# Cross-attention and a quantised feed-forward layer on eight cores: a new order on all engines, with the inverse sums repeated along rows by GpSimd

## The chip, the cores and the metric

One Trainium2 chip, all 8 cores, one batch element each. The time is the device time of the slowest core in microseconds. Every core runs the same program on its own element; nothing passes between cores.

## What is computed

The reference, cut to one layer. The context is 1500 x 128, the rows 56 x 128; there are 16 heads of 64, and one key and one value ("null") shared by all heads stand in front of the context's.

```python
def attention(x, context, Wq, Wkv, Wo, g_in, g_out, null_kv):   # x: 56 x 128, context: 1500 x 128
    q = (stable_layernorm(x, g_in) @ Wq) * 64 ** -0.5            # 16 heads of 64
    k, v = jnp.split(context @ Wkv, 2, axis=-1)                  # null key and value put in front
    attn = softmax(q @ k.T)                                      # per head, 56 x 1501
    return stable_layernorm((attn @ v) @ Wo, g_out)

x = x + attention(layernorm(x), ctx, ...)
y = layernorm(x)
h = silu(bitlinear(y, w_gate)) * bitlinear(y, w_up)              # 512 wide; rows to 8 bits, weights to -1, 0, 1
x = x + bitlinear(h, w_down)
```

## The kernel before, in words

Keys and values are never formed. Each head's queries are multiplied by its key weights (`queries`, `key_queries`), which gives 16 x 56 = 896 rows of 128 numbers, `qk`: seven row tiles of 128. `score_tile(t)` multiplies a tile by the transposed context, in three banks of 512 keys (`BANKS`), as three products of high and low parts (`qk_hi`, `qk_lo`, `ctxT_hi`, `ctxT_lo`) into three PSUM banks; even tiles use banks 0 to 2 of `scores`, odd ones 3 to 5. The last bank also takes the null key's score.

On each tile follow, in this order: `maximum` and `row_maximum` on VectorE (one reduction over 1501 numbers from tile 2 on, one for each bank before), `exp` on ScalarE with the row sum beside it, and the split of `probs` into 16-bit halves. `first_high_parts` on ScalarE casts banks 0 and 1, `last_high_part` on VectorE bank 2; `low_part` subtracts, for bank 1 on VectorE, for banks 0 and 2 on GpSimd (tile 0: GpSimd bank 2 only). SyncE sends each bank of both halves through a DMA transpose into `pT` (`transposed`, L345), tile by tile and bank by bank in one queue, 18 in all; before each it waits for the halves, and `halves` has three buffers. Tile 6 is not sent that way: TensorE turns it (`turn`), ScalarE and VectorE write its halves (`turned_high`, `turned_low`).

`context_sum(t)` multiplies the transposed probabilities by the context (`ctx_parts`, high and low), 36 matmuls of 128 columns into `attn`. `drain_attn(t)` on VectorE scales the result by the context's scale and by the inverse row sums, which must lie along the free dimension: `invert_sums` on VectorE makes a column, `repeat_inverses` on ScalarE repeats it over 128 columns into `inv_rows`, `spread_sums` on TensorE transposes that, `copy_spread` on ScalarE copies it to SBUF. Then `values_of(g)` multiplies by the value weights for the heads of a group, `copy_values` copies them, `project(g)` multiplies by `Wo`; `o_filled` says that the projection is complete. The null value goes its own way: `null_output` (TensorE) and `copy_null_output`; `null_probability` (GpSimd), a transpose in `spread_sums`, `copy_nulls`, and two small DMAs of SyncE's (L366, L368) that stand behind all transposes in its queue.

The context's scale is found on the way: `sum_squares` on ScalarE, `square_total` on TensorE, `context_square` on VectorE, `context_root` on GpSimd, then `high_context` (GpSimd, three pieces) and `low_context` (VectorE, three pieces). The feed-forward weights are rounded by `sum_weights`, `weight_total`, `weight_scales`, `round_weights` (GpSimd, two operations for each of three weights) and one operation on VectorE (L794). From L801 on VectorE carries the norms and the feed-forward layer; matmuls of ones (`keep_warm`) fill TensorE's waits there.

Each engine's order is written out by hand: the blocks at the end of `sync`, `gpsimd`, `scalar`, `vector` and `tensor`. Instructions of an engine start in that order; waits are on semaphores.

## Time and profile before

| | |
|---|---|
| median of 3 runs | 74.01 us (73.64 to 74.3) |
| profiled execution | 73.77 us; span of its slowest core, core 2, 72.2 us |
| spans of the eight cores | 70.8 to 72.2 us |
| TensorE matmul, weight load | 59.9 us (83%), 49.3 us (68%) |
| VectorE, ScalarE, GpSimd | 47.9 us (66%), 33.5 us (46%), 27.3 us (38%) |

The time is a little longer than the span, which runs from a core's first to its last instruction. Busy shares are averages over stages with different limits. A number in brackets behind a row is the idle time of the engine just before that instruction, with what ended it. PE is TensorE, DVE VectorE, ACT ScalarE, POOL GpSimd, SP SyncE; L676 is line 676 of the kernel.

### The profile page before, as it was taken

What the parts mean: (1) busy time and instruction counts of PE and PEld (TensorE: products, weight loads), DVE (VectorE), ACT (ScalarE), POOL (GpSimd) and SP (SyncE); (2) the same over time, 40 slices, a digit from 0 to 9 for tenths busy, and PEclk for the clock granted to TensorE, in tenths of its full rate; (3) what the DMA queues carried; (4) which work ended last, traced back from release to release, by engine and by line L of the source; (5) the groups of instructions that cost most, each with busy time, mean ns of one, the idle gap of its engine ahead of it and who ended that gap; (6) DMA issues with size and microseconds to landing.
All of it is one profiled execution on the core that took longest, in us unless ns stands there. A gap on an engine that the chain in (4) does not pass through costs nothing.

```text
span 72.2 us, 1866 instructions; the slowest of 8 cores (70.8 to 72.2 us)
## 1 busy us (share of the span) xinstructions
PE 59.9 (83%) x554; PEld 49.3 (68%) x554; DVE 47.9 (66%) x122; ACT 33.5 (46%) x70; POOL 27.3 (38%) x40
## 2 busy tenths in 40 slices
PE   1999879999399879985998699689899999919650
PEld 1774657788387778866967589469789968707430
DVE  0341394588879999999899657866701268866840
ACT  2500361644999696048982881598131073004010
POOL 3430000006804997927677544251198202130000
PEclk9999999999999999999999999999999999999999
DMA  0689999989205972999909999909960000000000
GB/s 0 142 166 265 336 267 290 361 285 323 105 0 115 173 147 47 174 187 178 79 10 281 199 178 194 170 2 194 184 129 16 7 0 0 0 0 0 0 9 16
DMA packets 20570, 9.44 MB, mean 131 GB/s; under 512 B 19233, under 2 KB 19408, under 8 KB 20560
## 3 DMA queue, kind: packets, MB, share of 16 engines
q1 hardware_dynamic: 20560, 9.32, 65.4%
q8 instruction: 5, 0.08, 0.7%
q14 instruction: 5, 0.04, 0.2%
HBM read 4.56 MB, written 0.03 MB: 64 GB/s over the span
## 4 chain that ended last, share of the span: by engine, by line
PE 33%; DMA 18%; DVE 12%; SPq 10%; ACT 9%; issue 8%; POOL 5%; DVEq 1%; ACTq 0%; POOLq 0%
DMA ctxT<-in_ctxT 9%; SPq L345 9%; DMA pT<-halves 8%; ACT probs L479 5%; PE scores L925 4%; PE scores L1043 3%; PE scores L926 3%; PE scores L927 3%; PE attn L1007 3%; ACT halves L490 3%; DVE part_neg L645 2%; POOL halves L404 2%; PE attn L1009 2%; PE attn L1008 2%; PE scores L940 2%
## 5 line engine op out<-in xcount | busy, mean ns | idle before, releaser
L404 POOL TENSOR_TENSOR halves<-probs,halves 128x512 f16<-128x512 f32 x11 | 14.7, 1334 | 11.0 <-DVE halves L676 8.9
L1007 PE MATMUL attn<-pT,ctx_parts 128*128 128x128 f16 x72 | 12.6, 219 | 2.8 <-DMA pT<-halves 1.1
L479 ACT ACTIVATE probs<-scores,neg_max 128x1501 f32<-128x1501 f32 (+2 forms) x11 | 11.6, 1057 | 5.6 <-DVE neg_max L656 4.1
L885 PE MATMUL attn<-ones 128*128 128x256 bf16 x80 | 12.1, 318 | 1.5 <-DVE ones L727 1.5
L645 DVE TENSOR_REDUCE part_neg<-scores 128x1 f32<-128x1501 f32 (+2 forms) x11 | 12.4, 1145 | 1.3 <-PE scores L930 1.3
L1009 PE MATMUL attn<-pT,ctx_parts 128*128 128x128 f16 x72 | 12.6, 219 | 0.0
L1008 PE MATMUL attn<-pT,ctx_parts 128*128 128x128 f16 x72 | 12.6, 219 | 0.0
L885 PEld LDWEIGHTS attn<-ones 128*128 128x128 bf16 x80 | 8.7, 113 | 3.9 <-issue 1.9
L1007 PEld LDWEIGHTS attn<-pT,ctx_parts 128*128 128x128 f16 x72 | 7.0, 98 | 3.9 <-issue 3.9
L925 PE MATMUL scores<-ctxT_hi,qk_hi 128*128 128x512 f32 (+1 forms) x21 | 9.0, 428 | 0.7 <-DVE qk_lo L624 0.5
L926 PE MATMUL scores<-ctxT_lo,qk_hi 128*128 128x512 f32 (+1 forms) x21 | 8.2, 389 | 0.0
L927 PE MATMUL scores<-ctxT_hi,qk_lo 128*128 128x512 f32 (+1 forms) x21 | 8.1, 388 | 0.0
L1008 PEld LDWEIGHTS attn<-pT,ctx_parts 128*128 128x128 f16 x72 | 7.0, 98 | 0.0
L1009 PEld LDWEIGHTS attn<-pT,ctx_parts 128*128 128x128 f16 x72 | 7.0, 98 | 0.0
L490 ACT CAST halves<-probs 128x1024 f16<-128x1024 f32 x6 | 6.3, 1046 | 0.8 <-ACT probs L479 0.6
L925 PEld LDWEIGHTS scores<-ctxT_hi,qk_hi 128*128 128x128 f32 x21 | 4.0, 189 | 1.8 <-issue 1.1
L385 POOL TENSOR_TENSOR ctx_scale<-ctx_square,minus_half 128x1 f32<-128x1 f32 x1 | 0.6, 565 | 11.8 <-DVE ctx_square L633 11.8
L685 DVE TENSOR_TENSOR halves<-probs,halves 128x512 f16<-128x512 f32 x7 | 4.8, 683 | 0.4 <-ACT halves L490 0.4
L381 POOL TENSOR_TENSOR rstd<-var_eps,minus_half 56x1 f32<-56x1 f32 x3 | 1.7, 553 | 8.0 <-DVE var_eps L813 4.5
L710 DVE SCALAR_TENSOR_TENSOR attnT<-attn,inv_ctx,spread 128x128 f32<-128x128 f32 x6 | 2.0, 340 | 3.8 <-PE attn L1009 3.8
L927 PEld LDWEIGHTS scores<-ctxT_hi,qk_lo 128*128 128x128 f32 x21 | 3.9, 188 | 0.8
L926 PEld LDWEIGHTS scores<-ctxT_lo,qk_hi 128*128 128x128 f32 x21 | 4.0, 189 | 0.5
(155 smaller groups left out, 111.9 us busy)
## 6 DMA issues: line engine op xcount, KB each, us to landing
ctx<-in_ctx SPq DMA_DIRECT2D x1, 768.0 KB, 10.6
ffn<-in_ffn SPq DMA_DIRECT2D x1, 768.0 KB, 14.0
wo_nulls<-in_wo SPq DMA_DIRECT2D x1, 528.0 KB, 12.6
ctxT<-in_ctxT SPq DMA_DIRECT2D x1, 512.0 KB, 6.7
wqk<-in_wqk SPq DMA_DIRECT2D x1, 512.0 KB, 7.9
wv<-in_wv SPq DMA_DIRECT2D x1, 512.0 KB, 11.2
head<-in_wqk SPq DMA_DIRECT2D x1, 288.0 KB, 3.8
pT<-halves SPq DMA_TRANSPOSE x18, 3.5
```

The source lines that it names most:

```text
L345: sp.dma_start_transpose(pT[:, b, :, :, rows_of(t)].rearrange("p h c n -> p (h c) n"), halves[:, i, b, :, :].rearrange("p h n -> p (h n)") ...
L404: pool.tensor_tensor(halves[:, i, b, 1, :], probs[:, t % PROBS, b * BANK:(b + 1) * BANK], halves[:, i, b, 0, :], ALU.subtract).then_inc(lo ...
L479: nc.scalar.activation(probs[:, t % PROBS, b0 * BANK:c1], score_span(t, (b0, b1)), ACT.Exp, bias=neg_max[:, t:t + 1], accum_out=part_sum[: ...
L490: nc.scalar.copy(halves[:, i, 0:BANKS - 1, 0, :], probs[:, t % PROBS, 0:(BANKS - 1) * BANK].rearrange("p (b n) -> p b n", n=BANK)).then_in ...
L645: dve.tensor_reduce(part_neg[:, t, n:n + 1], score_span(t, (b0, b1)), AX.X, ALU.max, negate=True).then_inc(maxima_found, 1)
L885: nc.tensor.matmul(bank[:, 0:2 * P], warm[:, 0:P], warm, start=True, stop=True)
L925: nc.tensor.matmul(dst, qk_hi[:, rows], ctxT_hi[:, keys], start=True, stop=False)
L926: nc.tensor.matmul(dst, qk_hi[:, rows], ctxT_lo[:, keys], start=False, stop=False)
L927: last = nc.tensor.matmul(dst, qk_lo[:, rows], ctxT_hi[:, keys], start=False, stop=True)
L1007: nc.tensor.matmul(dst, ctx_parts[:, 0, c, :], pT[:, b, 0, i, rows], start=(c == 0), stop=False)
L1008: nc.tensor.matmul(dst, ctx_parts[:, 0, c, :], pT[:, b, 1, i, rows], start=False, stop=False)
L1009: last = nc.tensor.matmul(dst, ctx_parts[:, 1, c, :], pT[:, b, 0, i, rows], start=False, stop=(c == CHUNKS - 1))
```

## The change

It moves work between engines and within their orders; SyncE's block is the same.

- `last_high_part` goes from VectorE to ScalarE, `repeat_inverses` from ScalarE to GpSimd (a `tensor_scalar` product of `ones` with the column). GpSimd makes all three high contexts before its first low part.
- `square_total` goes up behind the first bank of score tile 1, `context_square` behind the second maximum of tile 0. A bank of score tile 2 goes before `key_queries(2)`. `null_output` goes up to before score tile 3, into `attn` in place of `side`. `low_context(0)` goes up to before `low_part(0, 0)`, `drain_attn(0)` to before `low_part(2, 1)`.
- The context sums run in the order 0, 1, 2, 3, 4, 6, 5 (`SUMS`, `PLACE`). The first three go to `attn`, then `scores[3]` and `attn` take turns. The first two banks of sum 4 go between the turnings of tile 6. The groups of values are other pairs of heads to match.
- The rounding of the weights is clipped first and rounded after on GpSimd, and ScalarE takes the rounding constant off (`whole_weights`, three operations), in place of one operation on VectorE. The feed-forward scales are made earlier on VectorE.

The diff, cut to its core:

```diff
+SUMS = tuple(range(TILES - 2)) + (TILES - 1, TILES - 2)
+PLACE = tuple(SUMS.index(t) for t in range(TILES))
+
+GROUPS = (((0, 1), 2), ((2, 3), 4), ((4, 7), 6), ((5, 6), 7))
...
-        attn_bank = [attn[:]] * (TILES - 1) + [scores[:, 3]]
+        attn_bank = [attn[:]] * 3 + [scores[:, 3], attn[:]] * 2
...
+            def repeat_inverses(t):
+                pool.wait_ge(inv_ready, t + 1)
+                pool.tensor_scalar(inv_rows[:, t, :], ones[:], inv_sum[:, t:t + 1], 1.0, ALU.mult, ALU.mult
+                                   ).then_inc(inv_rows_ready, 1)
...
-            high_context(0)
-            high_context(1)
+            for n in range(BANKS):
+                high_context(n)
             for t in range(TILES):
                 for b in POOL_BANKS[t]:
                     low_part(t, b)
-                if t == 0:
-                    high_context(2)
                 null_probability(t)
+                repeat_inverses(t)
...
+            def last_high_part(t):
+                i = t % HALVES
+                act.wait_ge(pads_cleared, 1)
+                act.wait_ge(exp_done, exps(t, BANKS - 1))
+                if t >= HALVES:
+                    act.wait_ge(pT_landed[i][BANKS - 1], 16 * landings(t - HALVES))
+                nc.scalar.copy(halves[:, i, BANKS - 1, 0, :], probs[:, t % PROBS, (BANKS - 1) * BANK:]
+                               ).then_inc(hi_ready, 1)
...
+            def whole_weights(k):
+                act.wait_ge(weights_rounded, k + 1)
+                nc.scalar.activation(ffn_q[:, k, :], ffn[:, k, :], ACT.Copy, bias=-ROUND).then_inc(weights_ready, 1)
...
             exp(1, 0)
+            last_high_part(0)
             first_high_parts(1)
             high_queries(3)
-            repeat_inverses(0)
+            copy_null_output()
+            last_high_part(1)
             for t in range(2, TILES - 1):
                 exp(t, 0)
                 first_high_parts(t)
-                repeat_inverses(t - 1)
+                last_high_part(t)
                 copy_spread(t - 2)
...
-                dve.tensor_tensor(low_neg[:, t:t + 1], part_neg[:, t, 0:1], part_neg[:, t, 1:2], ALU.min
+                dve.tensor_scalar(low_neg[:, t:t + 1], part_neg[:, t, 0:1], part_neg[:, t, 1:2], None, ALU.min
...
-            maxima(0)
+            maximum(0, 0)
+            maximum(0, 1)
+            low_maximum(0)
             context_square()
+            maximum(0, 2)
+            row_maximum(0)
...
+            low_context(0)
             low_part(0, 0)
             high_queries(2)
             low_queries(2)
             low_part(0, 1)
-            last_high_part(0)
             sum_rows(0)
             invert_sums(0)
             maxima(2)
-            low_context(0)
             low_context(1)
             low_queries(3)
-            last_high_part(1)
             low_part(1, 1)
...
             for t in range(2, TILES - 1):
-                last_high_part(t)
+                if t == 2:
+                    drain_attn(0)
                 low_part(t, 1)
                 invert_sums(t)
-                drain_attn(t - 2)
+                if t > 2:
+                    drain_attn(t - 2)
...
-            score_tile(1, (0, 1))
+            score_tile(1, (0,))
             square_total()
-            score_tile(1, (2,))
+            score_tile(1, (1, 2))
             queries(2)
+            score_tile(2, (0,))
             key_queries(2)
             key_queries(3)
-            score_tile(2)
+            score_tile(2, (1, 2))
+            null_output()
             score_tile(3)
             context_sum(0, (0, 1))
             spread_sums(0)
             score_tile(4)
-            null_output()
             context_sum(0, (2,))
...
             values_of(0)
-            for b in range(BANKS):
-                turn(TILES - 1, b)
+            context_sum(4, (0,))
+            turn(TILES - 1, 0)
+            context_sum(4, (1,))
+            turn(TILES - 1, 1)
+            turn(TILES - 1, 2)
             spread_sums(4)
-            context_sum(4)
+            context_sum(4, (2,))
             weight_total()
             values_of(1)
+            spread_sums(6)
+            context_sum(6)
             project(0)
             spread_sums(5)
             context_sum(5)
-            spread_sums(6)
-            context_sum(6)
             values_of(2)
```

## Rows read from the trace of the kernel before

**Rows 1.** The list of cores: span and mean granted clock.

```profile
core 2: 72.2 us, clock 0.998
core 3: 71.3 us, clock 0.969
```

**Rows 2.** Timeline of core 2, TensorE: start, duration (us), instruction, shapes, idle before.

```profile
15.02 0.40 PE L925 MATMUL scores<-ctxT_hi,qk_hi 128*128 128x512 f32 x1
...
19.20 0.45 PE L908 MATMUL attn<-q,wqk 128*128 128x112 f32 x2 [1.17 <-DVE q L613]
...
22.67 0.47 PE L925 MATMUL scores<-ctxT_hi,qk_hi 128*128 128x512 f32 x1 [0.17 <-issue]
...
25.78 0.22 PE L1007 MATMUL attn<-pT,ctx_parts 128*128 128x128 f16 x1 [0.73 <-DVE ctx_parts L639]
...
33.23 0.22 PE L1007 MATMUL attn<-pT,ctx_parts 128*128 128x128 f16 x1 [0.93 <-DVE attnT L710]
...
40.58 0.22 PE L1007 MATMUL attn<-pT,ctx_parts 128*128 128x128 f16 x1 [0.66 <-DMA pT<-halves]
...
51.97 0.61 PE L1043 MATMUL scores<-wo_nulls,values 128*56 128x128 f32 x4 [0.22 <-DVE wmean L720]
```

**Rows 3.** Who waited for whom: us in total, times, longest us.

```profile
PE scores L940 <- ACT probs L479: 0.9, 2, 0.7
```

**Rows 4.** Timeline of core 2, VectorE.

```profile
34.96 1.41 DVE L676 CAST halves<-probs 128x512 f16<-128x512 f32 x1
...
59.79 0.28 DVE L802 TENSOR_REDUCE row_max<-scores 56x1 f32<-56x128 f32 x1 [0.60 <-PE scores L1043]
```

**Rows 5.** Timeline of core 2, SyncE's issues; x2 stands for two together.

```profile
34.51 4.58 SPq L345 DMA_TRANSPOSE pT<-halves  x2
...
39.23 2.65 SPq L345 DMA_TRANSPOSE pT<-halves  x2
...
56.02 0.61 SPq L368 DMA_DIRECT2D null_heads<-null_flat  x1
```

**Rows 6.** The chain of waits, core 2: start, length, from issue to landing.

```profile
34.51 5.94 DMA pT<-halves
```

**Rows 7.** A stretch of core 2: engines' busy us, last the clock, DMA share, GB/s.

```profile
36.00:36.50 0.50, 0.50 (x4) 0.41 (x3) 0.50 (x2) 0.50 (x1) 0.08 (x1) 1.00 0.00 0
```

**Rows 8.** Timeline of core 2, TensorE: starts of score tile 6, context sum 3, values.

```profile
41.22 0.48 PE L925 MATMUL scores<-ctxT_hi,qk_hi 128*128 128x512 f32 x1
...
43.62 0.22 PE L1007 MATMUL attn<-pT,ctx_parts 128*128 128x128 f16 x1
...
45.73 0.45 PE L1030 MATMUL scores<-attnT,wv 128*64 128x56 f32 x8
```

**Rows 9.** Timeline of core 2, ScalarE.

```profile
15.07 0.19 ACT L454 ACTIVATION_READ_ACCUMULATOR squares<-ctxT 128x1 f32 x1
...
18.13 0.35 ACT L461 ACTIVATE q<-side 64x224 f32<-64x224 f32 x1 [0.71 <-PE side L894]
...
31.87 1.51 ACT L479 ACTIVATE probs<-scores,neg_max 128x1501 f32<-128x1501 f32 x1
```

**Rows 10.** Groups by line and shape: count, busy us, mean ns, idle before.

```profile
L404 POOL TENSOR_TENSOR halves<-probs,halves 128x512 f16<-128x512 f32 x11 | 14.7, 1334 | 11.0 <-DVE halves L676 8.9 <-ACT halves L490 2.1
...
L685 DVE TENSOR_TENSOR halves<-probs,halves 128x512 f16<-128x512 f32 x7 | 4.8, 683 | 0.4 <-ACT halves L490 0.4
L676 DVE CAST halves<-probs 128x512 f16<-128x512 f32 x6 | 4.1, 679 | 0.3
...
L449 ACT CAST ctxT_hi<-ctxT 128x512 fp32r<-128x512 f32 x1 | 0.6, 620 | 0.5 <-DMA ctxT<-in_ctxT 0.5
```

**Rows 11.** Timeline of core 2, GpSimd.

```profile
25.53 1.68 POOL L404 TENSOR_TENSOR halves<-probs,halves 128x512 f16<-128x512 f32 x1
...
34.92 1.16 POOL L404 TENSOR_TENSOR halves<-probs,halves 128x512 f16<-128x512 f32 x1 [1.10 <-ACT halves L490]
```

**Rows 12.** A stretch of core 3, columns as in rows 7.

```profile
20.00:22.00 2.00, 2.00 (x9) 1.81 (x8) 1.63 (x4) 2.00 (x4) 0.00 (x0) 0.50 0.00 0
```

More of the change, by code:

```diff
@@ L798, in _ @@
                                      ALU.mult, ALU.mult)])
+            drain_attn(6)
+            drain_attn(5)
             dve.wait_ge(o_filled, 1)
@@ L964, in null_output @@
                 pe.wait_ge(wo_loaded, 16)
-                pe.wait_ge(spread_copied, 1)
+                pe.wait_ge(qk_lo_ready, 3)
                 for p in range(PAIRS):
-                    last = nc.tensor.matmul(side[0:H, P:P + D], wo_nulls[:, PAIRS * D + H - 2 - 2 * p:PAIRS * D + 2 * H - 2 - 2 * p],
+                    last = nc.tensor.matmul(attn[0:H, P:P + D], wo_nulls[:, PAIRS * D + H - 2 - 2 * p:PAIRS * D + 2 * H - 2 - 2 * p],
                                             wo[:, p, :], start=(p == 0), stop=(p == PAIRS - 1))
@@ L1023, in values_of @@
                     pe.wait_ge(turned_lo_ready, turns(TILES - 1, 0))
-                h0, h1 = READY[g], READY[g + 1]
-                pairs = [((h0 + 1 - e) // 2, (h1 + 1 - e) // 2) for e in range(2)]
-                pe.wait_ge(attn_drained, GROUPS[g][1])
-                for e, (p0, p1) in enumerate(pairs):
-                    for p in range(p0, p1):
+                pairs, sums = GROUPS[g]
+                pe.wait_ge(attn_drained, sums)
+                for p in pairs:
+                    for e in range(2):
                         h = 2 * p + e
@@ L1041, in project @@
                 pe.wait_ge(values_ready, g + 1)
[L1042 removed]
+                for p in GROUPS[g][0]:
                     last = nc.tensor.matmul(output, values[:, p, :], wo[:, p, :],
[L1044 removed]
+                                            start=(p == 0), stop=(p == GROUPS[-1][0][-1]))
                 if g == len(GROUPS) - 1:
```

85 lines of the change are left out of this document (34 added, 51 removed).

## The prediction

> **What bounds the kernel now.** I read the list of cores first: the page is core 2, the slowest, 72.2 us; core 3, whose clock fell for a while (mean 0.969), is shorter, 71.3 us, so the clock is not what sets the end [rows 1]. Then TensorE's timeline with its waits, as TensorE is the busiest engine and the change is mostly a new order. The reader is to see that up to the output projection it works almost without a break. Its larger breaks are 1.17 us for the third piece of queries, 0.73 us for the low context parts, 0.93 us for the first drain of `attn` and 0.66 us for a transpose that has not landed [rows 2]; then 0.9 us in two waits for the exponentials of the last tile, the longer of 0.7 us [rows 3]. Short ones are the 0.17 us before score tile 3 and 0.22 us before the first projection [rows 2]. From 59.79 us a chain on VectorE runs to the end [rows 4], 72.2 - 59.8 = 12.4 us; the change leaves it alone. So some 5 us of breaks before it can be won, 7% of the time.
>
> The fourth break is not made by an engine. SyncE issues 18 transposes in order. Two take 2.65 us, one each 1.39 us with the gap, but the pair that begins at 34.51 us takes 4.58 us [rows 5], and its first one lands 5.94 us after its issue [rows 6]. In the half microsecond from 36.0 us the DMA engines moved nothing [rows 7]. No row shows what stops them; I call it the pause. Three transposes, one tile, cost SyncE 3 x 1.39 = 4.2 us; a tile costs TensorE 43.62 - 41.22 = 2.40 us for scores and the transposed inverses and 45.73 - 43.62 = 2.11 us for its context sum, 4.5 us [rows 8]. The two are nearly level, so a pause eats whatever lead SyncE has.
>
> **The change, stage by stage.** I work out when TensorE reaches the same places as before, against the profiled execution: span 72.2 us, time 73.77 us, 1.57 us around the span. The median of the runs, 74.01 us, is 0.24 above.
>
> *To 31 us.* `square_total` moves ahead of bank 1 of score tile 1, a place that TensorE reaches at 15.02 us [rows 2]; but ScalarE's second sum of squares ends at 15.07 + 0.19 = 15.26 us [rows 9]. With a hop of 0.15 us between engines that is a new wait of 0.4 us. Queued behind it are the rest of score tile 1 and `queries(2)`, so ScalarE's copy of those queries at 18.13 us [rows 9] comes at 18.5 us. `context_square` now stands ahead of the third maximum of tile 0, which makes the first exponential 0.5 us later; that is covered by the 0.71 us that ScalarE waited before the same copy [rows 9], and without it would be 0.5 us more on its whole chain. A bank of score tile 2 (a third of 2.3 us, 0.7 us) goes into the 1.17 us break, but its bank 2 then waits some 0.6 us for `exp(0, 2)`, late with the copy. At the end of score tile 2 only 0.1 us is won. `null_output` goes to where TensorE waited 0.17 us for `exp(1)`: with the hop 0.3 us. It is moved, not removed; score tile 3 comes 1.4 us later, and nobody waits, as VectorE reads it over 3 us later. Behind it the 0.73 us break goes, 0.8 us with the hop, since `low_context(0)` now runs while VectorE waits for its first high part, on a high context that GpSimd makes ahead of all low parts. TensorE is 0.1 + 0.3 + 0.8 = 1.2 us early at the third bank of context sum 0.
>
> *31 to 41 us.* VectorE loses `last_high_part`, six casts with a mean of 679 ns [rows 10], one of them 1.41 us [rows 4]. Three of them and `low_part(2, 1)` (683 ns [rows 10]) leave the place ahead of `drain_attn(0)`: 4 x 0.68 = 2.7 us, of which TensorE's earlier arrival lets 1.5 us through. Context sum 1 starts at 31.65 instead of 33.23 us. ScalarE takes the casts: a 128x512 cast from SBUF is 0.62 us there [rows 10] (bounds: nothing in a wait, 1.41 us as long as the longest on VectorE; 0.62 us is the same shape on the same engine), and it gives up repeating the inverses. It has room: `exp(3)`, at 31.87 us [rows 9], waits for VectorE's maximum, and I get 31.1 us. GpSimd repeats the inverses: a product of 128x128, between nothing and the 1.16 us of its subtraction of 128x512 [rows 11]; I take a quarter of that, 0.3 us, by size. Its cover is the 11.0 us in which GpSimd waits for high parts [rows 10]; uncovered it costs 7 x 0.3 = 2 us, and the next low part and its transpose are late. `low_maximum` in another form works on one column, off the path: nothing, at most 0.5 us either way.
>
> The transposes gain less. VectorE's `low_part(1, 1)` ends where it did, since the context parts stand ahead of it, and `low_part(2, 1)`, now behind the drain, ends at 32.1 us: its transpose goes at 32.35 instead of 33.07 us, and from there SyncE is never free. With the pause as before, the third transpose of tile 2 is issued at 33.75 and lands at 33.75 + 5.94 = 39.7 us. Of a lead of 1.6 us 0.7 us is left at the end of context sum 2; the break grows from 0.66 to about 2.2 us.
>
> *41 to 60 us.* The second bank for context sums takes away a wait for a drain that the trace doesn't show: nothing. `context_sum(4, (0,))`, a third of 2.0 us, stands in the 0.7 us break, bank 1 in the other 0.2 us, and the 0.22 us before the projection goes: 1.1 us. The turned tile 6 goes ahead of tile 5, whose last transpose gets 2 us of room, so a second pause (the issues near 46 us show one) stays hidden. `whole_weights` on ScalarE, 3 x 0.62 us, stands in its waits for TensorE; the cover gone, the second of them would hold up `copy_values(2)` by up to 0.6 us. What it replaces on VectorE was ahead of nothing.
>
> Sum: 0.7 + 1.1 = 1.8 us. 73.77 - 1.8 = 72.0 us, and from the median 72.2 us; I say **72.1 us**.
>
> **One rule weighed.** The cast of 1.41 us began 0.04 us after a subtraction of GpSimd's and ended behind it [rows 4, 11]; a low part on VectorE kept 683 ns in the mean of seven [rows 10], while GpSimd's took 1.68 instead of 1.16 us [rows 11]. So it was mostly GpSimd that waited for VectorE. The Trainium skill, SBUF — State Buffer, on the shared port pair, says that the pair is an exclusive lock for a whole instruction, that an operation of VectorE with two SBUF inputs takes it against GpSimd's reads too, and that the order of issue decides who blocks. By the rows the low parts hold their time and the gain is 1.8 us; by the rule with GpSimd first it would be 0.7 us. That is the second rival.
>
> **The rivals.**
> - *No pause on the path* (0.22): it falls where SyncE has slack. Then context sum 2 ends at 38.2 instead of 41.2 us and the end gains 3.0 + 1.1 = 4.1 us: 69.8 us, 69.4 to 71.2 with lesser waits coming up. Against it: 4.58 us for two transposes when SyncE was busy, and it will be busy there again.
> - *VectorE blocked by GpSimd* (0.16): `low_part(1, 1)` behind a subtraction of 1.16 us. For it: GpSimd works earlier than before, just there. Tile 2's transposes go 1.15 us later than in my sum, 0.45 us later than before; with the 1.1 us that is a gain of 0.7 us: 73.3 (to 73.9) us.
> - *The pause costs the clock* (0.09), the side of slower. The break of 2.2 us is longer than any now. Core 3 had a granted clock of 0.50, the level of 1.2 GHz, in all of the 2 us from 20 us [rows 12], just behind the break for the queries (1.17 us on core 2). Halved behind context sum 2 for as much work as a tile (4.5 us), the end comes 4.5 us later: 76.6 us; for half as much, 74.4 us. It decides from a loss of 1.8 us on. Against it: core 3 had the fall and is not the last core.
> - *The order does nothing* (0.03): filled waits come back as the next ones; 74.0 us.
>
> **How the numbers follow.** My own case has 0.50, 71.2 to 73.1 us, from the hops and from the bounds of cast and repeat. The range reaches down to the middle of the first rival and up to the smaller clock loss: 69.9 to 74.3 us. Faster by over 1% (below 73.3 us; 1% is about what this measurement can tell from no change): 0.50 + 0.22 + a third of the second rival, 0.77. Within 1%: the rest of it and the last, 0.14. Slower: 0.09.
>
> **What would show it.** Right: no wait ahead of context sum 0 and of the turning of tile 6; a new one of 0.4 us before `square_total`; casts of 0.62 us on ScalarE; tile 2's transposes 0.7 us earlier; a wait of about 2 us in context sum 2; VectorE's statistics at 58.0 us. Wrong: GpSimd's low parts above 1.5 us throughout; a granted clock that falls after 38 us; or the last projection waiting for `null_heads`, whose DMA is issued at 56.02 us now [rows 5] and has to come 1.8 us earlier with the rest.

## The result, and the profile after

The changed kernel takes 81.25 us (median of 4 runs, 81.08 to 82.26), beside 73.83 us for the kernel before (73.02 to 74.3): 1.1075 times as long, 95% interval 1.0928 to 1.1221. It is slower by 7.4 us where 1.8 us less was predicted. The profiled execution took 81.15 us; its page is core 5, the slowest. Of every kernel some runs come out slower, on one die or by over 1.5% of its fastest, and the ratios in this text leave those out. The list of cores, which answers to [rows 1] (in this and the later fences, rows between those shown are left out):

```profile
core 3: 75.0 us, clock 0.977
core 4: 78.8 us, clock 0.935
core 5: 79.0 us, clock 0.953
```

All eight cores are late, and none is at full clock in the mean. TensorE's timeline on core 5, which answers to [rows 2]:

```profile
15.12 0.58 PE L986 MATMUL attn<-ctx_sum,ones 128*128 128x1 f32 x4 [0.23 <-ACT squares L461]
19.49 0.45 PE L918 MATMUL attn<-q,wqk 128*128 128x112 f32 x2 [0.29 <-DVE q L630]
31.59 0.22 PE L1020 MATMUL attn<-pT,ctx_parts 128*128 128x128 f16 x1 [0.59 <-DVE attnT L719]
38.42 0.22 PE L1020 MATMUL attn<-pT,ctx_parts 128*128 128x128 f16 x1 [1.54 <-DMA pT<-halves]
39.93 0.47 PE L935 MATMUL scores<-ctxT_hi,qk_hi 128*128 128x512 f32 x1
48.28 0.22 PE L1020 MATMUL attn<-pT,ctx_parts 128*128 128x128 f16 x1 [2.05 <-DMA pT<-halves]
62.34 1.07 PE L1055 MATMUL scores<-wo_nulls,values 128*56 128x128 f32 x4 [4.81 <-ACT values L534]
```

The last but one is a wait that was not in the forecast, 2.05 us ahead of the second piece of context sum 4; the last, 4.81 us ahead of the third projection, has no counterpart before at all. Who keeps ScalarE's copy of the values is seen in the timelines of GpSimd and ScalarE:

```profile
53.16 2.00 POOL L423 TENSOR_SCALAR ffn<-ffn,wscale 128x512 f32<-128x512 f32 x1 [5.02 <-DVE wscale L732]
55.33 1.94 POOL L426 TENSOR_SCALAR ffn<-ffn 128x512 f32<-128x512 f32 x1 [0.16 <-POOL ffn L423]
57.24 2.00 POOL L423 TENSOR_SCALAR ffn<-ffn,wscale 128x512 f32<-128x512 f32 x1
59.41 1.93 POOL L426 TENSOR_SCALAR ffn<-ffn 128x512 f32<-128x512 f32 x1 [0.16 <-POOL ffn L423]
```

```profile
57.36 0.63 ACT L538 ACTIVATE ffn_q<-ffn 128x512 bf16<-128x512 f32 x1 [2.47 <-POOL ffn L426]
61.43 0.63 ACT L538 ACTIVATE ffn_q<-ffn 128x512 bf16<-128x512 f32 x1 [3.44 <-POOL ffn L426]
61.96 0.39 ACT L534 COPY values<-scores 128x112 f32<-128x112 f32 x2
```

GpSimd's two steps of rounding take 2.00 and 1.94 us for a third of the weights. Before, on core 2, they took 0.69 and 0.62 us:

```profile
52.17 0.69 POOL L415 TENSOR_SCALAR ffn<-ffn,wscale 128x512 f32<-128x512 f32 x1 [3.09 <-DVE wscale L723]
53.02 0.62 POOL L418 TENSOR_SCALAR ffn<-ffn 128x512 f32<-128x512 f32 x1 [0.16 <-POOL ffn L415]
```

`whole_weights(1)` stands in ScalarE's queue ahead of `copy_values(2)`, so the copy comes at 61.96 us. VectorE's statistics (its first reduction over the projected output), which began at 59.79 us before [rows 4], wait 8.21 us behind the last drain. VectorE's timeline:

```profile
56.59 0.35 DVE L719 SCALAR_TENSOR_TENSOR attnT<-attn,inv_ctx,spread 128x128 f32<-128x128 f32 x1 [2.40 <-PE attn L1022]
65.16 0.28 DVE L812 TENSOR_REDUCE row_max<-scores 56x1 f32<-56x128 f32 x1 [8.21 <-PE scores L1055]
```

What the 4.81 us cost besides is in stretches of core 5 (columns as in [rows 7]): the granted clock, third number from the end, goes to 0.50, the level of 1.2 GHz, for the six microseconds behind the wait.

```profile
58.00:62.00 4.00, 0.00 (x0) 0.00 (x0) 0.00 (x0) 0.57 (x2) 3.84 (x3) 0.92 0.00 0
62.00:64.00 2.00, 1.66 (x7) 1.00 (x8) 0.00 (x0) 0.35 (x3) 1.84 (x2) 0.50 0.00 0
66.00:68.00 2.00, 2.00 (x12) 1.42 (x10) 1.29 (x6) 1.61 (x3) 0.58 (x1) 0.50 0.01 4
```

From the start of the third projection to the statistics it is 65.16 - 62.34 = 2.8 us, where before it was 59.79 - 58.13 = 1.7 us on core 2.

### The profile page after: what moved, and what is told of

Same layout as the page of the kernel before. It is cut to its first block, busy times and chain, and to the rows that moved or that the text cites. A ratio compares the mean times of both kernels' runs of the same rounds, so it can differ in the third digit from the quotient of the medians.

```text
span 78.8 us, 1872 instructions; the slowest of 8 cores (75.0 to 79.0 us)
## 1 busy us (share of the span) xinstructions
PE 64.1 (81%) x554; PEld 51.8 (66%) x554; DVE 44.3 (56%) x115; ACT 35.8 (45%) x72; POOL 36.1 (46%) x47
## 4 chain that ended last, share of the span: by engine, by line
PE 30%; DVE 18%; issue 13%; POOL 12%; ACT 8%; SPq 7%; DMA 7%; DVEq 1%; ACTq 0%; POOLq 0%
PE attn L895 13%; DMA pT<-halves 7%; SPq L348 7%; DVE part_neg L662 6%; POOL ffn L423 5%; POOL ffn L426 5%; DVE halves L693 3%; PE scores L1055 3%; ACT squares L461 2%; PE scores L950 2%; ACT probs L486 2%; POOL halves L407 2%; PE side L918 2%; PE attn L918 1%; ACT halves L497 1%
## 5 line engine op out<-in xcount | busy, mean ns | idle before, releaser
L407 POOL TENSOR_TENSOR halves<-probs,halves 128x512 f16<-128x512 f32 x11 | 13.6, 1249 | 6.0 <-ACT halves L507 3.4
L895 PE MATMUL attn<-ones 128*128 128x256 bf16 x80 | 13.4, 339 | 1.5 <-DVE ones L736 1.5
L1020 PE MATMUL attn<-pT,ctx_parts 128*128 128x128 f16 x60 | 11.2, 226 | 3.7 <-DMA pT<-halves 3.1
L662 DVE TENSOR_REDUCE part_neg<-scores 128x1 f32<-128x1501 f32 (+2 forms) x11 | 12.4, 1144 | 1.8 <-PE scores L940 1.8
L1022 PE MATMUL attn<-pT,ctx_parts 128*128 128x128 f16 x60 | 11.2, 226 | 0.0
L1021 PE MATMUL attn<-pT,ctx_parts 128*128 128x128 f16 x60 | 11.2, 226 | 0.0
L1020 PEld LDWEIGHTS attn<-pT,ctx_parts 128*128 128x128 f16 x60 | 6.3, 106 | 4.6 <-issue 4.4
L423 POOL TENSOR_SCALAR ffn<-ffn,wscale 128x512 f32<-128x512 f32 x3 | 6.0, 2003 | 6.4 <-DVE wscale L732 6.4
L1055 PE MATMUL scores<-wo_nulls,values 128*56 128x128 f32 x16 | 3.4, 353 | 4.5 <-ACT values L534 4.5
L1021 PEld LDWEIGHTS attn<-pT,ctx_parts 128*128 128x128 f16 x60 | 6.1, 101 | 0.1
L1022 PEld LDWEIGHTS attn<-pT,ctx_parts 128*128 128x128 f16 x60 | 6.1, 101 | 0.0
L426 POOL TENSOR_SCALAR ffn<-ffn 128x512 f32<-128x512 f32 x3 | 5.8, 1932 | 0.5 <-POOL ffn L423 0.5
L693 DVE TENSOR_TENSOR halves<-probs,halves 128x512 f16<-128x512 f32 x7 | 5.9, 845 | 0.0
L538 ACT ACTIVATE ffn_q<-ffn 128x512 bf16<-128x512 f32 x3 | 1.9, 630 | 8.8 <-POOL ffn L426 8.8
L388 POOL TENSOR_TENSOR ctx_scale<-ctx_square,minus_half 128x1 f32<-128x1 f32 x1 | 0.6, 579 | 11.1 <-DVE ctx_square L650 11.1
L1055 PEld LDWEIGHTS scores<-wo_nulls,values 128*56 128x56 f32 x16 | 2.2, 166 | 5.1 <-issue 5.0
## 6 DMA issues: line engine op xcount, KB each, us to landing
wo_nulls<-in_wo SPq DMA_DIRECT2D x1, 528.0 KB, 12.4
```

What stands on the lines that cost most here:

```text
L407: pool.tensor_tensor(halves[:, i, b, 1, :], probs[:, t % PROBS, b * BANK:(b + 1) * BANK], halves[:, i, b, 0, :], ALU.subtract).then_inc(lo ...
L423: pool.tensor_scalar(ffn[:, k, :], ffn[:, k, :], wscale[:, k:k + 1], -1.0, ALU.mult, ALU.max).then_inc(weights_step, 1)
L426: pool.tensor_scalar(ffn[:, k, :], ffn[:, k, :], 1.0, ROUND, ALU.min, ALU.add).then_inc(weights_rounded, 1)
L662: dve.tensor_reduce(part_neg[:, t, n:n + 1], score_span(t, (b0, b1)), AX.X, ALU.max, negate=True).then_inc(maxima_found, 1)
L693: dve.tensor_tensor(halves[:, i, b, 1, :], probs[:, t % PROBS, b * BANK:(b + 1) * BANK], halves[:, i, b, 0, :], ALU.subtract).then_inc(vec ...
L895: nc.tensor.matmul(bank[:, 0:2 * P], warm[:, 0:P], warm, start=True, stop=True)
```

## The experiments

Three numbers are read from each trace, the median over its cores: when the statistics begin, how long from there to the issue of the output's DMA, and how long from that issue to the end of the span. The time itself is that of the slowest core. The traces come from several chips, and the start of the statistics is good to some 0.3 us between them; each ratio is to the kernel before on the same chip.

| kernel | statistics | to the issue | to the end | ratio to before (95%) |
|---|---|---|---|---|
| before | 59.0 us | 10.70 us | 1.8 us | |
| after | 64.1 | 11.1 | 2.6 | 1.1075 (1.0928 to 1.1221) |
| order alone | 58.8 | 11.1 | 1.8 | 1.0225 (1.0176 to 1.0274) |
| rounding alone | 62.7 | 10.9 | 1.8 | 1.0707 (1.0655 to 1.0759) |
| values first | 57.7 | 17.5 | 1.8 | 1.0909 (1.0819 to 1.0999) |
| early half | 57.5 | 11.85 | 1.7 | 1.0029 (0.9992 to 1.0065) |
| late half | 59.4 | 10.71 | 1.8 | 1.0196 (1.0143 to 1.0249) |
| three transposes more | 58.8 | 10.68 | 1.9 | 1.0143 (1.0068 to 1.0217) |
| repeat alone | 58.7 | 10.70 | 1.8 | 1.0045 (1.0017 to 1.0074) |
| early half, 40 blanks | 57.5 | 11.04 | 1.8 | 0.9944 (0.9908 to 0.9979) |
| quick pairs | 57.7 | 10.99 | 1.8 | 1.0123 (1.0060 to 1.0186) |
| early half, shifted | 58.2 | 10.70 | 1.8 | 0.9888 (0.9798 to 0.9978) |
| all of it together | 57.9 | 10.91 | 2.7 | none |

**1. The order alone.** The changed kernel with the rounding of before:

```diff
-                pool.tensor_scalar(ffn[:, k, :], ffn[:, k, :], wscale[:, k:k + 1], -1.0, ALU.mult, ALU.max
+                pool.tensor_scalar(ffn[:, k, :], ffn[:, k, :], wscale[:, k:k + 1], ROUND, ALU.mult, ALU.add
...
-                pool.tensor_scalar(ffn[:, k, :], ffn[:, k, :], 1.0, ROUND, ALU.min, ALU.add
+                pool.tensor_scalar(ffn[:, k, :], ffn[:, k, :], -ROUND, 1.0, ALU.add, ALU.mult
...
-            whole_weights(0)
-            whole_weights(1)
...
-            whole_weights(2)
...
+            dve.wait_ge(weights_rounded, 3)
+            dve.tensor_scalar(ffn_q[:], ffn[:], 1.0, -1.0, ALU.min, ALU.max)
```

> The changed kernel with the weights rounded as before: GpSimd multiplies and adds the rounding constant, takes it off, and one operation on VectorE behind the last drain clips to bf16; no whole_weights on ScalarE. Theory (the slow form): GpSimd's two operations on 128x512 take 0.69 and 0.62 us again instead of 2.0 and 1.9 us, ScalarE doesn't hold copy_values(2), the 4.8 us wait before the second projection goes, and with it the fall of the granted clock to 0.5 behind it. From the last drain (54.4 to 57.8 us on the eight cores of the changed kernel) it is 2.4 us to the statistics and 12.4 us to the end: slowest core about 72.6, time 73 to 74 us, equal to the kernel before within 1%. Rival (the order itself costs): the time stays above 78 us. Rival (only my sum, as predicted): 72.1 us.

74.36 us. Four fifths of the loss are gone, but the new order is still slower than the old. In the trace cores 2 and 3 have a granted clock of 0.81 from 29 us to the end, and all four runs have such a pair of cores:

```profile
core 2: 72.3 us, clock 0.887
core 4: 72.6 us, clock 0.968
```

No run with the same order in experiment 10 has such cores, and that kernel is behind by less, so part of the 2.25% may be this. It is not shown: core 4 is as late without it. There TensorE waits 1.93 us in context sum 4, and behind that its clock is at 0.50 from 48 to 50 us. The kernel before, on another chip, has cores at 0.81 too, in one run of nineteen (78.64 us).

**2. The rounding alone.** The opposite: before, with the new pairs and `whole_weights`.

> The kernel before with only the new rounding: clip first on GpSimd, whole_weights(0) and (1) on ScalarE before copy_values(2), whole_weights(2) behind copy_values(3), no clip on VectorE. Theory (the slow form): GpSimd starts at 52.2 us and has the second weight after 4 operations of 2 us at 60.5 us, copy_values(2) is held from 57.7 to about 61.1 us, a wait of 3.4 us; the clock falls behind it and costs 1 to 2 us more: 78 to 80 us. Rival (the order costs): under 75 us.

78.02 us, the larger part of the loss by itself. TensorE waits 3.2 us for `copy_values(2)`. The table of waits on its core 2, total, times and longest:

```profile
PE scores L1048 <- ACT values L522: 3.2, 1, 3.2
```

**3. The copies of the values ahead of the roundings.**

```diff
-            whole_weights(0)
-            whole_weights(1)
             copy_values(2)
             copy_values(3)
+            whole_weights(0)
+            whole_weights(1)
             whole_weights(2)
```

> The changed kernel with copy_values(2) and (3) ahead of all three whole_weights on ScalarE; GpSimd's slow operations stay. Theory: the wait before the second projection goes, but the roots of the norms stand behind the rounding in GpSimd's order, so the first root can start only when 6 operations of 2 us are done, at 65.4 us on the slowest core where it started at 66.7 us; VectorE waits for it about 4 us. Time 79 to 80 us, so most of the loss stays with the hold on ScalarE gone. Rival (the hold on ScalarE is all of it): the same as the run with the old rounding, 73 to 74 us.

79.42 us. ScalarE's queue is mended, and the statistics come at 57.7 us, 1.3 us earlier than before (59.0 us), where the prediction had 1.8 us. But GpSimd is still rounding, and its square root for the normalisation stands behind. VectorE on core 0:

```profile
58.04 0.28 DVE L812 TENSOR_REDUCE row_max<-scores 56x1 f32<-56x128 f32 x1 [2.07 <-PE scores L1055]
65.09 0.34 DVE L832 SCALAR_TENSOR_TENSOR x<-z,rstd,xin 56x128 f32<-56x128 f32 x1 [4.91 <-POOL rstd L384]
```

So the place in ScalarE's queue was only the first place where the wait showed; its cause is GpSimd's slow steps.

**4. What GpSimd's pairs cost.** The kernel before, with twelve operations of GpSimd's on constant data behind the result:

```diff
+            pool.tensor_scalar(formed[:, 0, :], ones4[:], 1.0, 2.0, ALU.mult, ALU.add)
+            pool.tensor_scalar(formed[:, 1, :], ones4[:], 1.0, 2.0, ALU.mult, ALU.max)
...
+            pool.tensor_scalar(formed[:, 11, :], ones4[:], 1.0, None, ALU.mult)
```

> The kernel before with twelve more operations of GpSimd, once the result is ready, on a tile of ones that nobody reads: 128x512 products and others with two scalars. Durations are read, not the time, which gets about 15 us longer. Theory: what costs is a maximum or minimum anywhere in the pair: mult-add, add-mult and subtract-mult near 0.65 us; mult-max, mult-min, min-add, max-add near 2.0 us, min-max more; a single max about 1.3, a single mult under 0.6 us; at 128 columns 0.6 against 0.3 us. Rival: it was the pointer operand or the neighbours on VectorE and not the operation: then all of them are near 0.65 us.

GpSimd's timeline; in order the pairs are mult-add, mult-max, mult-min, min-add, max-add, add-mult, min-max, subtract-mult, then mult-max and mult-add on 128x128, a single max and a single mult:

```profile
70.50 0.62 POOL L449 TENSOR_SCALAR formed<-ones 128x512 f32<-128x512 f32 x1 [0.16 <-POOL ones L447]
71.08 1.94 POOL L450 TENSOR_SCALAR formed<-ones 128x512 f32<-128x512 f32 x1
72.99 1.92 POOL L451 TENSOR_SCALAR formed<-ones 128x512 f32<-128x512 f32 x1
74.88 1.93 POOL L452 TENSOR_SCALAR formed<-ones 128x512 f32<-128x512 f32 x1
76.78 1.92 POOL L453 TENSOR_SCALAR formed<-ones 128x512 f32<-128x512 f32 x1
78.66 0.62 POOL L454 TENSOR_SCALAR formed<-ones 128x512 f32<-128x512 f32 x1
79.25 0.61 POOL L455 TENSOR_SCALAR formed<-ones 128x512 f32<-128x512 f32 x1
79.83 1.93 POOL L456 TENSOR_SCALAR formed<-ones 128x512 f32<-128x512 f32 x1
81.73 0.65 POOL L457 TENSOR_SCALAR formed<-ones 128x128 f32<-128x128 f32 x1
82.34 0.30 POOL L458 TENSOR_SCALAR formed<-ones 128x128 f32<-128x128 f32 x1
82.60 1.50 POOL L459 TENSOR_SCALAR formed<-ones 128x512 f32<-128x512 f32 x1
84.06 1.49 POOL L460 TENSOR_SCALAR formed<-ones 128x512 f32<-128x512 f32 x1
```

The expectation was wrong in three places. Max and min are not slow as such: min-max takes 0.61 us, and subtract-mult 1.93. A single operation takes 1.5 us, more than twice a quick pair. Three pairs of eight are quick, and nothing in their names says which.

**5. The early half alone** (order alone, with the late order of before: `SUMS = tuple(range(TILES))` and what hangs on it).

> The order change without its late part: weights rounded as before, and from context sum 3 on TensorE, ScalarE and VectorE in the order of the kernel before (tile 6 turned in one go, context sums 0 to 6 in order, one bank for six of them, values for pairs 4, 5 and 6, 7). Theory (density): it is the filled waits of the first 33 us that bring two neighbouring cores to a granted clock of 0.81 from about 30 us on, as in the run of the order alone (74.4 us against 72.9 us): a pair of cores again has a mean below 0.9 and the time is 74 to 75 us. Rival (the late order brings it): no core below 0.96, time 72.0 to 73 us.

73.16 us beside 73.05: level. No core is below 0.96, so the filled waits of the first 33 us do not bring the level of 0.81 by themselves. The statistics come 1.3 us earlier than with three transposes more or with the repeat alone, 1.5 us than before, and 1.15 us of that is lost again behind them. TensorE on core 2, and two stretches of it:

```profile
62.87 0.24 PE L1113 MATMUL side<-identity,z 56*128 56x56 f32 x1 [1.39 <-DVE z L846]
64.11 4.02 PE L890 MATMUL attn<-ones 128*128 128x256 bf16 x20
```

```profile
65.00:66.00 1.00, 1.00 (x7) 0.69 (x6) 0.95 (x3) 0.00 (x0) 0.00 (x0) 0.50 0.00 0
66.00:67.00 1.00, 1.00 (x6) 0.72 (x5) 0.73 (x4) 0.00 (x0) 0.00 (x0) 0.50 0.00 0
```

Before, that wait was 1.06 us, the clock stayed at 1.00, and the 20 blank matmuls of `keep_warm` took 2.36 us. Here they take 3.69 to 4.03 us, and the transposes of the hidden rows stand behind them. It is so on six of the eight cores, for part or all of the 20; on cores 1 and 7 the same wait of 1.39 us left them at 2.36 us.

**6. The late half alone** (before, with `SUMS`, the pieces of context sum 4 and the group order of after).

> The kernel before with only the late part: context sum 4 in pieces between the turnings of tile 6, the order 0, 1, 2, 3, 4, 6, 5 with the second bank, the new groups of values. Early order, casts on VectorE, repeats on ScalarE and rounding as before. Theory (density of the first 33 us): no core at 0.81; what was predicted for this part, 0.9 us at the turning and 0.2 us at the projection, comes in part: 72.0 to 72.6 us against 72.9 us. Rival (the late order brings the low clock): a pair of cores below 0.9, 74 us. Rival (the second pause of the DMA eats it, as in the changed kernel, where the third piece of context sum 4 waited 0.6 to 2 us): 72.9 us, no gain.

74.59 us: 2% slower. The pieces of context sum 4 fill the waits for the exponentials as meant, and the second of them (not the third, as the expectation has it) meets a transpose that has not landed. Core 0:

```profile
48.61 0.22 PE L1015 MATMUL attn<-pT,ctx_parts 128*128 128x128 f16 x1 [2.07 <-DMA pT<-halves]
52.37 0.27 PE L963 MATMUL side<-identity,null_prob 128*7 128x128 f32 x1 [0.72 <-ACT inv_rows L502]
```

The last spread of the sums begins at 52.48 us there and at 52.62 us before, and the first projection, which stood ahead of it, is still to come. But the 0.72 us in the second row belong to this kernel alone: on five cores TensorE waits there for `repeat_inverses(6)` on ScalarE, which the changed kernel does on GpSimd, and no core of the changed kernel waits there. So the 2% is not what the late half costs in the changed kernel. Between experiments 5 and 10, which differ by it and by the rounding, the statistics come 0.2 us later. Core 4, the slowest here, has no such wait; its clock is at 0.50 from 52 to 54 us, behind a wait of 1.64 us in context sum 4.

**7. Three transposes more.** Before, with three blank transposes queued ahead of the first real one, to see whether the pause follows a count of transposes or the time.

> The kernel before with three more DMA transposes of a blank tile, issued by SyncE behind the loads, which nobody reads. They test what the pauses of the DMA are. Theory (a count): the DMA stops after a number of transposes; in the kernel before it is in the seventh to ninth and again seven or so later, so with three more it comes three earlier, in the fourth to sixth, where SyncE has slack, and context sum 2 no longer waits 0.66 us: about 0.5 to 1 us faster. Rival (a time): the pauses stay near 36 and 48 us and the time is the same. Rival (the blank transposes delay the loads or the first real ones): slower by 1 to 3 us.

74.11 us, 1.4% slower, with the statistics and the way to the issue as before; the output's transfer took 1.95 to 2.8 us on four cores (1.75 us before), and the rest is open. In half-microsecond stretches, the ones in which the DMA engines moved nothing lie, over the eight cores of this kernel, at 27.0 to 30.0, 35.0 to 39.5 and 45.5 to 49.0 us; in the kernel before at 26.5 to 29.5 (one core more at 30.5), 35.5 to 37.0 and 47.0 to 50.0 us; after, which issues earlier, at 27.0 to 28.0, 35.0 to 36.0 and 44.5 to 47.0 us. Rows for the second, core 3 of this kernel and core 2 before:

```profile
35.00:35.50 0.50, 0.50 (x6) 0.46 (x4) 0.50 (x2) 0.50 (x3) 0.50 (x1) 1.00 0.00 0
```

```profile
35.50:36.00 0.50, 0.50 (x4) 0.38 (x3) 0.50 (x1) 0.50 (x1) 0.50 (x1) 1.00 0.00 0
```

The first needs no cause of its own in the kernel before: on core 2 SyncE issues nothing from 25.3 to 27.3 us, as it waits for the halves. For the second there is a plainer sign, the transposes that take over 4.5 us to land. Before, they are issued at 31.7 to 35.2 us, on all cores; here at 31.2 to 34.9 us, on all but core 0. A count would have drawn them some 4 us forward (three transposes at 1.39 us). They keep roughly to the time, whatever was queued. What makes them stays open.

**8. The repeats alone on GpSimd.**

> The kernel before with only the repeating of the inverse sums moved from ScalarE (0.405 us each) to GpSimd (0.37 us each in the changed kernel). Theory: hidden on both sides, same time within 0.5%; the low parts of GpSimd begin up to 0.4 us later in tiles 1 and 2. Rival: GpSimd is late with the low parts of tile 1, SyncE with all transposes behind them, 0.4 us slower.

73.33 us, 0.3 us slower. One of them takes 0.37 us (predicted 0.3). The statistics come no later than before (58.7 beside 59.0 us), so what the 0.3 us are is not shown.

**9. The early half with 40 blank matmuls.**

```diff
-WARM, WARM_X, WARM_Q, WARM_K, WARM_NORM, WARM_HIDDEN = 22, 3, 3, 8, 32, 20
+WARM, WARM_X, WARM_Q, WARM_K, WARM_NORM, WARM_HIDDEN = 22, 3, 3, 8, 40, 20
```

> The early half alone (old late order, old rounding), with 40 blank matmuls instead of 32 ahead of the transpose of the quantised rows. One blank matmul of that group takes 3.67 / 32 = 0.115 us, so eight more fill 0.92 us of the wait of 1.39 us and leave 0.47 us. Theory A (the early half won 1.5 us ahead of the statistics and gave it back because TensorE's wait of 1.39 us was followed by a granted clock of 0.50, which stretched the next 20 blank matmuls from 2.36 to 3.75-4.0 us, with the transposes of the hidden rows queued behind them): the clock stays 1.00 in 62 to 68 us, the 20 matmuls take 2.36 us again, statistics to the end is 12.4 + 0.35 us as VectorE keeps its extra wait, and the median falls by some 1.0 us from 73.2 to about 72.2 us, a ratio near 0.988. Rival B (the clock falls for what the whole kernel did before, not for that wait): the clock still falls in some cores' tails and the time stays at 73.0 to 73.3 us. Rival C (the denser run draws the level 0.81, on a pair of cores): 74 us or more.

72.65 us (12 runs) beside 73.06: faster, if by less than hoped. The mechanism is as expected. Core 2:

```profile
63.02 0.24 PE L1113 MATMUL side<-identity,z 56*128 56x56 f32 x1 [0.52 <-DVE z L846]
64.26 2.36 PE L890 MATMUL attn<-ones 128*128 128x256 bf16 x20
```

The clock holds at 1.00 behind the wait, and the statistics to the issue take 11.04 us on every core. By the table 59.0 - 57.5 - 0.34 = 1.2 us of the early half's gain should now be left, by the median times 0.4 us is. The table has the median core and the time the slowest: on cores 2 and 6, the two latest, the output's transfer takes 2.4 and 2.7 us instead of 1.8; why is open.

**10. The whole change, with quick pairs.**

```diff
-                pool.tensor_scalar(ffn[:, k, :], ffn[:, k, :], wscale[:, k:k + 1], -1.0, ALU.mult, ALU.max
+                pool.tensor_scalar(ffn[:, k, :], ffn[:, k, :], wscale[:, k:k + 1], ROUND, ALU.mult, ALU.add
...
-                pool.tensor_scalar(ffn[:, k, :], ffn[:, k, :], 1.0, ROUND, ALU.min, ALU.add
+                pool.tensor_scalar(ffn[:, k, :], ffn[:, k, :], ROUND + 1.0, ROUND - 1.0, ALU.min, ALU.max
```

> The whole changed kernel, with one edit: GpSimd rounds the weights by multiply and add ROUND, and clips them by the pair min, max between ROUND - 1 and ROUND + 1; ScalarE's whole_weights stays as in the changed kernel. Both pairs took 0.61 to 0.62 us for 128x512 where the changed kernel's took 1.92 to 2.00 us. Theory A (all of the loss beyond the new order is the price of GpSimd's pairs): six operations take 3.7 instead of 11.9 us, ScalarE's copy of the last values no longer waits, the first projection's wait of 4.8 us goes, and the time is that of the order alone, 74.4 us, 73.9 to 74.9, a ratio near 1.02 against the kernel before. Rival B (the three roundings on ScalarE, ahead of the copies of the values, cost by themselves, 0.63 us each): one wait of 0.6 us or more before the projections remains and the time is 75.0 to 76.0 us. Rival C (GpSimd's repeats and roundings block VectorE): the statistics still come after 60 us with the wait behind a drain.

73.41 us, where the changed kernel takes 81.25. Nothing else was touched, but the two ran on different chips, so each is set against the kernel before on its own. By the medians the changed kernel is 7.4 us behind it and this one 0.35 us (73.41 beside 73.06 us); by the ratios it is 10.75% and 1.23%. Either way the choice of pairs costs 7.0 to 7.1 us, nine tenths of the loss. The statistics are at 57.7 us. No wait for `copy_values` is left, so the three roundings on ScalarE are hidden, as predicted. Part of what the order wins is lost again in the tail: to the clock behind TensorE's wait of 1.34 us there on three cores (11.8 us to the issue), and to the break of 0.33 us of the next experiment. Even so the median core of this trace ends 1 us earlier than before. The trace is of the fastest of the five runs; what makes the last core of the others late is open.

**11. A break shifted.** In the changed kernel and in experiments 1, 3, 5, 9 and 10, all with the early order, VectorE idles 0.29 to 0.33 us within the normalisation, on every core behind exactly 85 of its instructions in the profile, at `inv_size` in some and `var_eps` in others. This is experiment 9 with more instructions ahead:

```diff
+            for n in range(8):
+                dve.tensor_scalar(unused[0:N, n:n + 1], wmean[0:N, 0:1], 1.0 / INT8, None, ALU.mult)
             dve.wait_ge(o_filled, 1)
```

> The early half alone with 40 blank matmuls, as in the run before it, and eight operations more on VectorE, each on one column that nobody reads, in its wait of 1.20 us ahead of the statistics. In that run, and in every run with the early order, VectorE idled 0.30 to 0.33 us in the middle of the normalisation, each time behind exactly 85 counted instructions, on different lines (the reciprocal or var_eps), where before it had nothing. Theory A (the break belongs to a place in VectorE's stream of instructions, not to what it computes): eight instructions ahead shift it into a wait before the statistics, no such break stands behind the statistics, and the statistics to the end take 12.4 to 12.5 us instead of 12.8. The median falls from 72.65 us by 0.3 us to 72.3 us, a ratio near 0.990. Rival B (the break comes from the data or from another engine's access): it stands where it was, the time stays at 72.65 us, or the eight operations, 0.5 us in all, delay the statistics and it is slower. Rival C: the break moves eight instructions along and still lies in the chain.

In experiment 9, first fence, `inv_size` waits; here, second fence, it doesn't:

```profile
59.21 0.15 DVE L816 RECIPROCAL inv_size<-size 56x1 f32<-56x1 f32 x1 [0.30 <-DVE moments L814]
```

```profile
56.03 0.56 DVE L807 TENSOR_SCALAR unused<-wmean 56x1 f32<-56x1 f32 x8
58.02 0.15 DVE L818 RECIPROCAL inv_size<-size 56x1 f32<-56x1 f32 x1
```

On all eight cores the statistics to the issue are back at 10.70 us, 0.34 us less for eight instructions more. The ratio, 0.9888, rests on only two of its six runs; the others had one or two cores at 72 us and more, and the median of all six is 74.09 us beside 73.76. That eight instructions ahead take the break out of the chain is shown. Where it went is not: behind 85 instructions there now stands one of the eight, and no break. The size of the gain is not settled, and neither is what the break is.

**12. All of it together**: the whole change with quick pairs, 40 blank matmuls and the eight instructions.

> The whole changed kernel with GpSimd's quick pairs (the run of that name, 73.4 us), with 40 instead of 32 blank matmuls and the eight operations on VectorE. Against the other kernel of this call it differs by the late order, the clip on GpSimd and the three roundings on ScalarE. Theory A (the late order wins nothing, as the third stretch without transfers, near 45 us, holds the third piece of context sum 4 for 1.1 to 2.0 us, where the old order had 0 to 0.9 us; what the quick pairs' run lost besides was the clock in the tail and VectorE's break): the statistics stay at 57.5 to 58.0 us, the tail is 12.4 to 12.6 us, and the median is 72.4 us, 72.1 to 72.8, level with the other kernel within 0.3 us. Rival B (the wait near 48 us costs the clock behind it on some cores, whatever the tail does): a granted clock of 0.5 to 0.8 in 49 to 54 us and 73.0 us or more. Rival C (the late order wins its 1.1 us after all once the tail is mended): 71.3 to 71.7 us.

75.31 us in the median of its six runs, 73.89 the fastest, beside 73.76 us for the kernel before: no verdict from these, but rival B is to be seen on one core. Core 2 of the profiled execution waits in context sum 4, and then runs at 0.50:

```profile
47.87 0.22 PE L1022 MATMUL attn<-pT,ctx_parts 128*128 128x128 f16 x1 [2.17 <-DMA pT<-halves]
```

```profile
49.00:50.00 1.00, 1.00 (x6) 1.00 (x6) 0.00 (x0) 0.00 (x0) 0.00 (x0) 0.50 0.98 192
```

It is the last core, 73.9 us, with its statistics at 60.2 us. No other core has the fall, and yet the statistics spread with the wait: 56.4 us on core 5, which doesn't wait there, 59.1 us on core 7, which waits 1.96 us. So most of the delay comes with the waits; the fall, on one core of eight, is some 1.2 us on top by an estimate from cores 2 and 7. To the issue the tail is mended on all cores but for 0.2 us (10.91 us). But the output's transfer takes 2.4 to 3.4 us on seven of the cores instead of 1.75, which is about 1 us of the loss and has no cause that was shown.

## Why the prediction was wrong

- **The step that failed** is in "41 to 60 us": "`whole_weights` on ScalarE, 3 x 0.62 us, stands in its waits for TensorE; the cover gone, the second of them would hold up `copy_values(2)` by up to 0.6 us." The place was right: it is `whole_weights(1)` that holds `copy_values(2)`. The term was mis-sized because GpSimd's edited pair was not priced at all. The sum takes the two steps of `round_weights` to last what they did, 0.69 and 0.62 us; they take 2.00 and 1.94 us, and six of them 11.8 instead of 3.9 us. The wait is 4.81 us instead of 0.6 us. The sentence behind it, that what was replaced on VectorE "was ahead of nothing", was true, and drew the eye from the engine whose instruction was changed. Such a pair was not in the trace before, and the nearest row was GpSimd's 1.16 us for a 128x512 subtraction [rows 11]: with four steps of that from 53.16 us and 0.63 us on ScalarE, `copy_values(2)` would have come at 58.4 us, more than 1 us late. That would have taken most of the gain away and moved the range up, though not to 81 us: 2.00 us lay outside every row.
- **To 31 us**: right. TensorE is at the third bank of context sum 0 at 30.05 instead of 31.34 us, 1.3 us early (predicted 1.2), and context sum 1 starts at 31.59 us (31.65). The new wait ahead of `square_total` is 0.23 us (0.4), the one for `queries` 0.29 us.
- **31 to 41 us**: the mechanism was right, the pause was smaller. SyncE issues the third transpose of tile 2 at 33.77 us (predicted 33.75). But that transpose lands at 39.16 us (predicted 39.7), and what TensorE waits for is the one ahead of it, 1.54 us in front of the second bank. Score tile 6 starts at 39.93 instead of 41.22 us [rows 8]: a lead of 1.3 us at the end of context sum 2, where 0.7 us was predicted and the first rival had 3.0. The forecast break of 2.2 us does not follow from its own terms, 0.66 + 1.6 - 0.7 = 1.6 us; the 0.40 us that TensorE had waited ahead of the first bank of context sum 2 (core 2 before) were left out.
- **A second pause "stays hidden"**: wrong. Filling the waits for the exponentials brought context sum 4 forward onto transposes that the third stretch without transfers holds up (2.05 us on core 5). The late half, priced at a gain of 1.1 us, wins nothing: the statistics are at 57.5 us with the early half alone and at 57.7 us with both (experiments 5 and 10).
- **The sum** for the statistics looks better than it is: experiment 10 has them 1.3 us earlier than before, beside 1.8 us predicted. That is luck in part, as the early half gives 1.5 us (0.7 predicted) and the late half takes 0.2 us (a gain of 1.1 predicted).
- **"The change leaves it alone"**, of the 12.4 us from the statistics: wrong by up to 1.5 us. On core 2 of the changed kernel it is 11.40 + 2.58 = 14.0 us instead of 12.4. VectorE's break is 0.33 us of that and the output's transfer 0.8 us, whose cause is open; the rest comes with a clock that is still at 0.50 in the blank matmuls (32 of them take 5.46 instead of 3.67 us). With the slow pairs gone, the same break lengthened a wait of TensorE's from 1.06 to 1.34 and 1.39 us, and behind that the clock fell on three and six cores (experiments 10 and 5).
- **The rivals.** VectorE blocked by GpSimd: in part. `low_part(1, 1)` took 1.23 us at 26.91 us beside two subtractions of GpSimd's that took 2.74 us together, and VectorE's low parts 853 ns in the mean, where [rows 10] has 683; SyncE issues the transpose of that bank right behind it, at 28.22 us, and the next ones without a break, so the 0.55 us over 0.68 us may have cost part of the lead; no run separates it. The Trainium skill, SBUF — State Buffer, section "Who interferes with whom", has the order of issue decide who blocks. The trace agrees: the second subtraction began at 25.99 us, ahead of the low part, and ended at 27.60 us. The pause costs the clock: it was right as a mechanism, in another place. On core 4 of the changed kernel, alone of the eight, the clock fell behind the wait of 2.02 us in context sum 4 (fence below); in experiments 5 and 10 it fell in the tail. It was much smaller than the loss that came.

Core 4 of the kernel after, columns as in [rows 7]:

```profile
48.00:50.00 2.00, 2.00 (x18) 2.00 (x16) 0.00 (x0) 0.00 (x0) 0.00 (x0) 0.51 1.03 197
```

Groups by line and shape of the kernel after, which answer to [rows 10]:

```profile
L693 DVE TENSOR_TENSOR halves<-probs,halves 128x512 f16<-128x512 f32 x7 | 6.0, 853 | 0.0
L507 ACT CAST halves<-probs 128x512 f16<-128x512 f32 x6 | 3.7, 614 | 0.0
L412 POOL TENSOR_SCALAR inv_rows<-ones,inv_sum 128x128 f32<-128x128 f32 x7 | 2.6, 370 | 0.0
```

The casts on ScalarE (0.61 us; predicted 0.62) came as priced, and the repeats on GpSimd nearly (0.37; 0.3).

## What to carry to other kernels

Price every instruction whose operation changes, even where shape, engine and place stay the same: on GpSimd another pair of operations made three times the time, and the choice of it was worth 7 us. If an instruction is new to the trace, multiply the slowest row of that engine and shape by the count, leave room above it, and ask what is queued behind it on the next engine. And before work is moved to fill a wait, look up what it needs itself: here it only reached a later transfer sooner, and the longer wait that took the place of two short ones can cost the clock behind it as well. Last, set each time against the kernel before on its own chip: the bare medians of the changed kernel and of experiment 10 would have made it 7.8 us.

## What the runs showed of the hardware that was not expected

- GpSimd's `tensor_scalar` on 128x512 float32 takes 0.61 to 0.62 us for mult-add, add-mult and min-max, 1.92 to 1.94 us for mult-max, mult-min, min-add, max-add and subtract-mult, and 1.5 us for a single max or mult. The product by a column and then by 1.0, on 128x128, took 0.37 us.
- During the stream of transposes, near 36 and near 47 us, some transposes take over 4.5 us to land (most others 3.1 to 3.6 us), and on some cores the DMA engines move nothing for 0.5 to 1.5 us. The one near 36 us comes at much the same time with three transposes more in the queue: such transposes are issued from 31.7 to 35.2 us before, and from 31.2 to 34.9 us then.
- The granted clock fell to 0.50 behind waits of TensorE of 1.39 us in the tail (six cores of eight) and, in context sum 4, of 1.58 and 1.93 us (experiment 1), 1.64 us (experiment 6), 2.02 us (the changed kernel) and 2.17 us (experiment 12). It held behind 1.06 and 0.52 us in the tail, but in context sum 4 also behind 1.96 us (experiment 12), 1.99 us (experiment 10) and 2.07 us (experiment 6): the wait alone does not decide it.
- VectorE's break of 0.3 us stands behind the same count of its instructions, 85, on different lines, in six kernels with the early order; with eight instructions more ahead it is not there. In several kernels the output's transfer took 2.4 us and more on some cores, instead of 1.8 us. The level of 0.81 in the trace of experiment 1 came on two cores of one die, while the other two of that die were at 1.00. None of these has a cause that was shown.
